# Layer 1: routed rows fetched through a reverse map of slots and added straight to the residual rows

### What is the reference?

```python
xf = _layernorm(h).reshape(N, 192)                     # N = 1152
top_logits, top_idx = jax.lax.top_k(xf @ router_w.T, 2)  # 8 experts
top_w = jax.nn.softmax(top_logits, axis=-1)
for e in range(8):
    w_e = jnp.sum(top_w * (top_idx == e), axis=-1)
    y = jax.nn.silu(xf @ Wg[e].T) * (xf @ Wu[e].T)     # 768 hidden
    out = out + y @ Wd[e].T * w_e[:, None]
return h + out
```

### What does the change do?

In layer 1 alone, the slots are turned around: each slot is written as a row (slot modulo 108) and a column (slot divided by 108), both as one-hot matrices, and 22 matmuls of them give, for each slot, the token that sits in it; 44 more give its weight. An empty slot gets a row past the tokens and the weight 0. xn and the residual h go to device memory as plain rows. Each block of 324 slots then fetches its rows with three indirect gathers by token number, ScalarE applies the weight while it evicts the result, and three indirect DMAs add the rows to the residual rows. At the end one DMA copies the residual rows to the output. The buffer grows from 5,376 to 8,448 rows, so 11 zero fills are issued where there were 7, and in layer 0 up to 4 gathers fly at a time where it was 6.

```diff
+SLOTS0 = -(-BLOCKS[0] * BLOCK[0] // FILL_ROWS) * FILL_ROWS
+ROWS = TOKENS + G
+SLOTS = -(-(SLOTS0 + 2 * ROWS) // FILL_ROWS) * FILL_ROWS
+COLS = TB[1] * (BLOCKS[1] + 1)
+ROUND = 1.5 * 2.0 ** 23
...
+    row_hot = big[:G, 0:o_hot].bitcast(F16).rearrange("p (k t r) -> p k t r", k=2, t=NT)
+    col_hot, col_id, col_wh, col_wl = (
+        big[:G, o_hot + i * NT * COLS:o_hot + (i + 1) * NT * COLS].bitcast(F16).rearrange(
+            "p (k t a) -> p k t a", k=2, t=NT) for i in range(4))
+    nobody = sb("nobody", [G, COLS])
+    tok_of, wt_of = sb("tok_of", [G, COLS], U32), sb("wt_of", [G, COLS])
+    tok_in, tok_out = (sb(n, [G, 2, TB[1]], U32) for n in ("tok_in", "tok_out"))
+    wt_out = sb("wt_out", [G, 2, TB[1]])
+    xn_rows = slots_dram[SLOTS0:SLOTS0 + ROWS, :]
+    sum_rows = slots_dram[SLOTS0 + ROWS:SLOTS0 + 2 * ROWS, :]
...
-    FLYING = 6
+    FLYING = 4
...
+                if l == 1:
+                    for t in range(NT):
+                        sp.wait_ge(A[1]["out"], t + 1)
+                        sp.dma_start(sum_rows[t * G:(t + 1) * G, :], h[:, t, :]).then_inc(s_stored, 16)
+                    for t in range(NT):
+                        sp.wait_ge(n_xn, 3 * NT + t + 1)
+                        sp.dma_start(xn_rows[t * G:(t + 1) * G, :], xn[:, t, :]).then_inc(s_stored, 16)
...
-                for j in (3, 2, 1):
-                    store_y(2 * pairs[1] - j, j % 2)
-                for s in range(2):
-                    sp.wait_ge(y_out[l][s], 16 * pairs[1])
-                sp.sem_inc(m["ydone"], 1)
-
-            for t in range(NT):
-                rows = G if t < NT - 1 else LAST
-                sp.wait_ge(M[1]["comb"], t + 1)
-                sp.dma_start(out[t * G:t * G + rows, :], h[:rows, t, :]).then_inc(s_out, 16)
-            sp.wait_ge(s_out, 16 * NT)
+                    for j in (3, 2, 1):
+                        store_y(2 * pairs[1] - j, j % 2)
+                    for s in range(2):
+                        sp.wait_ge(y_out[0][s], 16 * pairs[1])
+                    sp.sem_inc(m["ydone"], 1)
+            for s in range(2):
+                sp.wait_ge(y_out[1][s], 16 * TB[1] * pairs[1])
+            sp.dma_start(out.rearrange("(p r) n -> p (r n)", p=128),
+                         sum_rows[0:TOKENS, :].rearrange("(p r) n -> p (r n)", p=128)).then_inc(s_stored, 16)
+            sp.wait_ge(s_stored, 16 * (2 * NT + 1))
...
-            for l in range(2):
-                m, b = M[l], B[l]
-                if l == 0:
-                    pool.wait_ge(s_zfill, 16 * (SLOTS // FILL_ROWS))
-                pool.wait_ge(m["idx"], 1)
-                for t in range(NT):
-                    rows = G if t < NT - 1 else LAST
-                    for k in range(2):
-                        nc.gpsimd.indirect_dma_start(
-                            out=slots_dram, out_offset=bass.IndirectOffsetOnAxis(ap=slot_i[:rows, k, t:t + 1], axis=0),
-                            in_=xn[:rows, t, :], in_offset=None).then_inc(m["scat"], 16)
-                pool.wait_ge(m["ydone"], 1)
-                for t in range(NT):
-                    for k in range(2):
-                        n = 2 * t + k
-                        if n >= FLYING:
-                            pool.wait_ge(*gathered(l, n))
-                        nc.gpsimd.indirect_dma_start(
-                            out=yg[:, k, t, :], out_offset=None, in_=slots_dram,
-                            in_offset=bass.IndirectOffsetOnAxis(ap=slot_i[:, k, t:t + 1], axis=0)
-                            ).then_inc(g_y[n % FLYING], 16)
...
+            m, b = M[1], B[1]
+            pool.wait_ge(m["idx"], 1)
+            pairs = blocks_of(pool, 1)
+            pool.wait_ge(s_stored, 16 * 2 * NT)
+            pool.wait_ge(m["tok"], 1)
+            def fetch(n, s):
+                wait_from(pool, b["tp"], n - 1)
+                nc.gpsimd.tensor_copy(tok_in[:, s, :], tok_of[:, bass.ds(TB[1] * n, TB[1])]).then_inc(m["cols"], 1)
+                pool.wait_ge(m["cols"], 2 * n + 1)
+                pool.sem_inc(m["cols"], 1)
+                for j in range(TB[1]):
+                    nc.gpsimd.indirect_dma_start(
+                        out=xg1[:, s, j, :], out_offset=None, in_=slots_dram, element_offset=SLOTS0 * D,
+                        in_offset=bass.IndirectOffsetOnAxis(ap=tok_in[:, s, j:j + 1], axis=0)).then_inc(xg_in[1][s], 16)
+            def columns_out(n, s):
+                if isinstance(n, int) and n == 0:
+                    pool.wait_ge(m["wts"], 1)
+                nc.gpsimd.tensor_copy(wt_out[:, s, :], wt_of[:, bass.ds(TB[1] * n, TB[1])])
+                nc.gpsimd.tensor_copy(tok_out[:, s, :], tok_of[:, bass.ds(TB[1] * n, TB[1])]).then_inc(m["put"], 1)
+            def add_rows(n, s, k):
+                pool.wait_ge(m["put"], 3 * n + 1)
+                if not isinstance(n, int) or n >= 1:
+                    pool.wait_ge(y_out[1][1 - s], 16 * TB[1] * (k + s))
+                for j in range(TB[1]):
+                    if j != 1:
+                        pool.wait_ge(b["ye"], 2 * n + 1 + j // 2)
+                        pool.sem_inc(m["put"], 1)
+                    nc.gpsimd.indirect_dma_start(
+                        out=slots_dram, element_offset=(SLOTS0 + ROWS) * D, out_offset=bass.IndirectOffsetOnAxis(ap=tok_out[:, s, j:j + 1], axis=0),
+                        in_=ysb1[:, s, j, :], in_offset=None, compute_op=ALU.add).then_inc(y_out[1][s], 16)
+            def step(n, s, k, more):
+                after_first = not isinstance(n, int) or n >= 1
+                if after_first:
+                    columns_out(n - 1, 1 - s)
+                if more:
+                    fetch(n + 2, s)
+                if after_first:
+                    add_rows(n - 1, 1 - s, k - 1 + s)
+            fetch(0, 0)
+            fetch(1, 1)
+            over_blocks(pairs, step)(pool)
+            last = 2 * pairs[1] - 1
+            columns_out(last, 1)
+            add_rows(last, 1, pairs[1] - 1)
+            pool.wait_ge(xg_in[1][0], 16 * TB[1] * (pairs[1] + 1))
...
+                    pe.wait_ge(m["hot"], 1)
+                    for n, (k, t) in enumerate(itertools.product(range(2), range(NT))):
+                        mm = nc.tensor.matmul(ps[:G, 2, 0:COLS], row_hot[:, k, t, :], col_id[:, k, t, :],
+                                              start=n == 0, stop=n == 2 * NT - 1)
+                    mm.then_inc(m["ids"], 1)
+                    pe.wait_ge(m["whot"], 1)
+                    for n, (c, k, t) in enumerate(itertools.product((col_wh, col_wl), range(2), range(NT))):
+                        mm = nc.tensor.matmul(ps[:G, 3, 0:COLS], row_hot[:, k, t, :], c[:, k, t, :],
+                                              start=n == 0, stop=n == 4 * NT - 1)
+                    mm.then_inc(m["ids"], 1)
                     pe.wait_ge(m["idx"], 1)
...
+                    pe.wait_ge(m["wts"], 1)
...
-                        wait_from(act, y_out[1][s], 16 * k)
-                        nc.scalar.mul(ysb1[:, s, 0:2, :], ps[:G, 6, 0:2 * D].rearrange("p (j n) -> p j n", j=2),
-                                      1 / W_SCALE).then_inc(b["ye"], 1)
-                    else:
-                        nc.scalar.mul(ysb1[:, s, 2, :], ps[:G, 7, 0:D], 1 / W_SCALE).then_inc(b["ye"], 1)
+                        act.wait_ge(m["put"], 3 * n + 1)
+                        wait_from(act, y_out[1][s], 16 * TB[1] * k)
+                    for j in ((0, 1), (2,))[i]:
+                        op = nc.scalar.activation(ysb1[:, s, j, :], ps[:G, 6 + j // 2, (j % 2) * D:(j % 2 + 1) * D],
+                                                  ACT.Copy, scale=wt_out[:, s, j:j + 1])
+                    op.then_inc(b["ye"], 1)
...
-                nc.vector.tensor_copy(niti[:, :], nit[:, 0:1])
+                op = nc.vector.tensor_copy(niti[:, :], nit[:, 0:1])
+                if l == 1:
+                    op.then_inc(m["idx"], 1)
...
+            def tokens_of_slots():
+                m = M[1]
+                third = cst[:G, C_THIRD:C_THIRD + NT].unsqueeze(1).to_broadcast([G, 2, NT])
+                link(nc.vector.scalar_tensor_tensor(out=quot[:, :, :], in0=slotf[:, :, :], scalar=1.0 / G, in1=third,
+                                                    op0=ALU.mult, op1=ALU.add))
+                link(nc.vector.tensor_scalar(quot[:, :, :], quot[:, :, :], ROUND, None, ALU.add))
+                link(nc.vector.tensor_scalar(quot[:, :, :], quot[:, :, :], -ROUND, None, ALU.add))
+                nc.vector.scalar_tensor_tensor(out=rest[:, :, :], in0=quot[:, :, :], scalar=-float(G), in1=slotf[:, :, :],
+                                               op0=ALU.mult, op1=ALU.add)
+                iota = cst[:G, C_IOTA_G:C_IOTA_G + G].unsqueeze(1).unsqueeze(1)
+                link(nc.vector.tensor_tensor(col_hot, iota[:, :, :, 0:COLS].to_broadcast([G, 2, NT, COLS]),
+                                             over_columns(quot[:, :, :]), ALU.is_equal))
```

(116 more changed lines are left out.)

### Where does the old version spend its time?

The page is one execution under the profiler, slowest core; times in us unless marked ns, Lnnn a source line. Parts: engine busy times, 40 slices in busy tenths (PEclk is TensorE's granted clock), DMA queues, the critical chain, the costliest instruction groups (busy, mean ns, idle before and its releaser), DMA issues.

```text
span 870.1 us, 20130 instructions
## 1 busy us (share of the span) xinstructions
PE 668.0 (77%) x7935; PEld 561.5 (65%) x7935; DVE 490.5 (56%) x1079; ACT 329.2 (38%) x650; POOL 131.5 (15%) x136
## 2 busy tenths in 40 slices
PE   4884389968698899999988579999966018999910
PEld 1673279966466899999756458888855005777710
DVE  2545858865733455555344557777855406777612
ACT  1232246633213454544211244454532106777500
POOL 3625200000270000000071000000000540000054
PEclk9998589965899999999999769999985558999965
DMA  6544400012223787888420000000000346565022
GB/s 173 180 114 102 191 3 4 4 29 55 70 63 86 191 232 224 240 229 231 128 65 18 0 2 2 2 2 2 2 1 0 96 113 182 148 181 166 19 75 67
DMA packets 38721, 80.32 MB, mean 92 GB/s; under 512 B 6899, under 2 KB 19779, under 8 KB 38650
## 3 DMA queue, kind: packets, MB, share of 16 engines
q1 hardware_dynamic: 32890, 66.30, 27.6%
q0 software_dynamic: 5760, 13.02, 4.8%
HBM read 66.38 MB, written 12.90 MB: 91 GB/s over the span
## 4 chain that ended last, share of the span: by engine, by line
PE 65%; DVE 13%; DMA 7%; POOL 5%; issue 4%; ACT 3%; SPq 1%; DVEq 0%; POOLq 0%; ACTq 0%
PE ps L603 15%; PE ps L368 8%; PE ps L371 8%; PE ps L377 7%; PE ps L926 7%; PE ps L878 5%; DMA big<-w 3%; PE ps L799 3%; DMA shared<-xcol 3%; POOL slots L550 2%; POOL big L559 2%; PE ps L586 2%; DVE xn L1399 2%; PE ps L734 1%; PE ps L650 1%
## 5 line engine op out<-in xcount | busy, mean ns | idle before, releaser
L550 POOL DMA_INDIRECT slots<-xn,slot_i x44 | 45.5, 1034 | 372.6 <-DVE slot_i L1660 359.8
L559 POOL DMA_INDIRECT big<-slots,slot_i x44 | 43.2, 983 | 308.0 <-SPq L490 295.2
L1384 DVE SCALAR_TENSOR_TENSOR shared<-wraw,shared 128x768 f16<-128x768 f32 x75 | 71.5, 954 | 19.8 <-ACT shared L1045 19.1
L1045 ACT ACTIVATE shared<-wraw 128x768 f16<-128x768 f32 x75 | 62.6, 837 | 20.1 <-DMA wraw<-e_wa 19.6
L926 PE MATMUL ps<-wd,hb 128*96 128x192 f32 x384 | 66.2, 329 | 0.7 <-ACT ysb L1212 0.7
L926 PEld LDWEIGHTS ps<-wd,hb 128*96 128x96 f32 x384 | 61.1, 163 | 3.4 <-issue 3.4
L614 PE MATMUL ps<-cst,xn 108*128 108x108 f32 (+1 forms) x88 | 18.0, 390 | 44.2 <-DVE xn L1399 38.1
L878 PE MATMUL ps<-wd,big 128*108 128x192 f32 x264 | 44.4, 328 | 8.6 <-DVE big L1693 8.6
L1177 ACT ACTIVATE silu<-ps 128x432 f32<-128x432 f32 (+1 forms) x36 | 17.9, 501 | 85.7 <-PE ps L379 81.2
L878 PEld LDWEIGHTS ps<-wd,big 128*108 128x108 f32 x264 | 42.5, 173 | 11.1 <-DVE big L1693 11.1
L614 PEld LDWEIGHTS ps<-cst,xn 108*128 108x128 f32 (+1 forms) x88 | 14.1, 209 | 47.8 <-issue 39.7
(11 more groups left out here) (280 smaller groups left out, 2153.7 us busy)
## 6 DMA issues: line engine op xcount, KB each, us to landing
wraw<-e_wa SPq DMA_DIRECT2D x48, 288.0 KB, 3.3
wd<-e_wd SPq DMA_DIRECT2D x24, 576.0 KB, 5.9
wraw<-e_wa SPq DMA_DIRECT2D x48, 192.0 KB, 3.6
wraw<-e_wa SPq DMA_DIRECT2D x48, 96.0 KB, 3.4
shared<-xcol SPq DMA_DIRECT2D x11, 408.4 KB
slots<-zero POOLq DMA_DIRECT2D x7, 576.0 KB, 6.2
big<-w SPq DMA_DIRECT2D x4, 907.5 KB
xg<-slots SPq DMA_DIRECT2D x16, 144.0 KB, 5.2
```

Source lines behind the costliest of these rows:

```text
L550: nc.gpsimd.indirect_dma_start(out=slots_dram, out_offset=bass.IndirectOffsetOnAxis(ap=slot_i[:rows, k, t:t + 1], axis=0), in_=xn[:rows, t ...
L559: nc.gpsimd.indirect_dma_start(out=yg[:, k, t, :], out_offset=None, in_=slots_dram, in_offset=bass.IndirectOffsetOnAxis(ap=slot_i[:, k, t: ...
L1045: nc.scalar.mul(wah[s][:, p, :], wraw[:, p, :], W_SCALE).then_inc(B[l]["wh"], 1)
L1384: nc.vector.scalar_tensor_tensor(out=wal[s][:, p, :], in0=wraw[:, p, :], scalar=W_SCALE, in1=wah[s][:, p, :], op0=ALU.mult, op1=ALU.subtra ...
```

### What were the times without the change?

| what | value |
|---|---|
| median of 3 runs | 874.2 us (867.99 to 876.35) |
| profiled execution | 871.99 us, its span 870.1 us |
| mean granted clock of TensorE | 0.868 of full speed |
| busy in the span: PE, DVE, ACT, POOL | 668.0, 490.5, 329.2, 131.5 us |
| chain that ended last | PE 65%, DVE 13%, DMA 7%, POOL 5% |
| DMA | 80.32 MB, mean 92 GB/s |

### What did the forecast say?

TensorE was taken to bound layer 1's blocks, GpSimd's serial indirect DMAs the stretches around them. Saving 12 us before and 28 after, 40 in sum, gave 834; with 2 for contention 836 us, range 826 to 852.

### Faster or slower?

The kernel now needs 4.1% less time.

| | before | after |
|---|---|---|
| median | 871.1 us (4 runs, 866.84 to 876.35) | 835.01 us (4 runs, 833.93 to 836.89) |
| profiled execution's span | 870.1 us | 835.1 us |
| mean granted clock | 0.868 | 0.886 |

The ratio is 0.9585, 95% interval 0.952 to 0.9651: faster by about 4%, or 36 us. Forecast were 836 us and 826 to 852.

A forecast was written before the change was run, and what follows sets the result against it.

The forecast's parts named there:

- 12 us at the start: Ahead of layer 1's blocks: the reverse map replaces 22 scatters, first product near 706 us instead of 718.3, 12 us earlier.
- 28 at the end: After layer 1's last results: adding scatters and one copy replace 22 gathers, end at 842 us instead of 870, 28 less.
- 2 given back to contention: Whole kernel: 2 us allowed for contention, taking the forecast from 834 to 836 us.
- three of them and their landing: After the last results leave ScalarE: three adding scatters and their landing take 4 to 5 us.
- The copy of 0.88 MB and the end: After the last adding scatters: the copy takes 6 to 8 us and the end about 1.
- the gathers of the first rows: Before layer 1's first product: three gathers at 1.25 us plus 2.3 to land, hidden behind the weights' arrays and matmuls.
- The map of weights: Before layer 1's first product: the weights' arrays take 4 us and their 44 matmuls 6, done at 701 us.
- The middle: Layer 1's blocks, between start and end: no change expected, row copies and extra fills going out while DMA is nearly idle.
- The six indirect DMAs of a block: In each layer 1 block: six indirect DMAs take about 8 us of GpSimd and fit into the block's 14 us.
- The way in which it could have come out slower: Layer 1's blocks: adding scatters make GpSimd set the pace, 48 us more, about 884 us; slower by over 1%: 0.03.

### Why was the prediction right?

**Main cause.** The kernel is 36 us faster because two serial trains of 22 indirect DMAs on GpSimd, one every 1.25 to 1.3 us, in which TensorE had no work, left the path: one ahead of layer 1's expert blocks and one behind them. With the old end alone put back the kernel took 860.5 us, and with the old start alone 849.1, where it takes 835.0 with both new. By these differences, taken across two sets of runs, the end is worth 25.5 us and the start 14.1, in sum 39.6. Against the kernel before in the same set (873.7 us), the new end alone gives 24.5 and the new start alone 13.2, in sum 37.7. Both are within 4 us of the 36 measured, and the medians of the kernel before alone lie between 871.1 and 875.2 in different sets of runs.

**The size.** Forecast were 836 us, by 12 us at the start, 28 at the end and 2 given back to contention. Measured are 835.0. That the two agree to 1 us is in part luck. The forecast began from 874.2 us, and the kernel before measured beside the change took 871.1, so that 38 us less were forecast and 36 came. In the two traces the start gave 14.0 us and the end 26.2, nothing was given back in the blocks, and the traced execution of the new kernel was 6.6 us later ahead of all this.

**The end.** It was forecast from durations in the trace of before: 12 us from the last eviction to the end, where it was 40. It became 13.7. The term that was too small is the adding scatters: three of them and their landing were put at 4 to 5 us, and the copy is issued 8.0 us after the last eviction: 0.3 until the first starts, 3.8 from the first to the third, 3.8 from the third's start to its landing. Each takes GpSimd 1.6 us and 0.3 more to the next, not 1.25, and the plain scatter of before landed in 2.3 us. With the add left out each took 1.0, the third landed in 2.6, and the stretch shrank to 11.5 us. The copy of 0.88 MB and the end, forecast at 7 to 9 us, took 5.7, which gave most of it back.

**The start.** Here one step missed. The prediction let the gathers of the first rows hide behind the map of weights and the weight splits, and so put the first product at 25.5 us after the slots (706 less 680.4). It came after 23.7 us, and not for that reason: with the map of weights left out it still came after 23.5. What ends last is GpSimd again. The pipeline turns block 1's rows ahead of block 0's first product, so six gathers stand ahead of it and not three, and the last lands 13.7 us after the tokens are known (695.85 to 709.57). The map of weights was priced too high as well (44 matmuls took 4.3 us, not 6). The two errors partly cancelled and left 1.8 us, which the total doesn't show and the trace does. In absolute time the first product was forecast at 706 and came at 710.7, since the slots came 6.6 us later in that execution. This is in the range of the variation between executions, as kernels with the old code of layer 1 show the same event at 680, 683 and 686 us; the 6.6 us were there already before layer 0's experts. A larger table of constants and more zero fills, put into the kernel before, cost less than 2 us in the median, and more is not shown.

**The middle.** Nothing was expected there, and 112.1 us became 110.8, as the old code also does where its granted clock is as high (110.9 us at a mean of 0.99, against 0.96 in the 112.1). GpSimd, idle in the blocks before, was busy 67 of the 111 us, and TensorE stayed at 19.5 to 20 of every 20 us. The six indirect DMAs of a block were put at 8 us of GpSimd, which is too low: from 715 to 820 us the adding scatters took 1.85 us each on average and the gathers 1.27, so six of them with 0.3 us behind each come to about 11 us of a block's 13.9 (110.8 by eight), an estimate from these means. They still fit, with less room than the forecast gave them. The way in which it could have come out slower, adding scatters so slow that GpSimd sets the pace of the blocks at 20 us each, didn't happen.

### What carries over to other kernels?

Look for stretches in which the engine that bounds the kernel has nothing to do, and ask what sets their pace: here 22 indirect DMAs in a row, each of 81 KB, cost their interval of 1.25 to 1.3 us 22 times. Such a train can be spread over the pipelined blocks, if the map that says which row goes where can be built quickly; here one-hot products gave it in 9 us. When only part of a train remains, count how many of its members the pipeline's fill wants before the first useful product, since those are still on the path. In the new kernel block 0's rows were ready at 708.0 us and its first product began at 710.7, behind the turning of block 1; up to 2.7 us may lie in that order, an estimate that no run has tried. And compare two executions from an event close to the change: the front of this program moved by 5 us among three traces of kernels that differ only in their table and fills.

### What did the runs show of the hardware?

- An indirect DMA of 108 rows of 768 B, in a train of 22, takes GpSimd 0.92 to 1.0 us and 0.3 to the next, as gather or scatter alike (a few took more, up to 2.2). With an add it takes 1.6 (1.59 to 2.33 over 24 of them).
- The adding scatter moves its rows one to a packet: 24 of them have 2,592 more packets of 512 B to 2 KB than the plain ones, 24 times 108, and 576 fewer of 2 to 8 KB; in all GpSimd's queue has 9,392 packets, against 6,704 without the add. The last one landed 3.8 us after its start, the plain one 2.6.
- The map was cheaper than row by row work: 22 matmuls of 108 by 108 with 51 columns took 2.25 us and 44 took 4.3, with a granted clock of 0.50 (the 1.2 GHz level) in the windows from 693 to 704 us.
- One copy of 864 KB within device memory took 5.7 us from its issue to the end of the span.
